# Attention probabilities transposed in 32x32 blocks by VectorE and moved by DMA, and two phases joined

**Profiler page.** The page is one execution under the profiler, slowest core; times in us unless marked ns, Lnnn a source line. Parts: engine busy times, 40 slices in busy tenths (PEclk is TensorE's granted clock), DMA queues, the critical chain, the costliest instruction groups (busy, mean ns, idle before and its releaser), DMA issues. The chain is left out here.

```text
span 1936.1 us, 37052 instructions
## 1 busy us (share of the span) xinstructions
PE 1777.9 (92%) x11631; PEld 1321.4 (68%) x11650; DVE 1303.0 (67%) x4474; ACT 1210.6 (63%) x3351; POOL 533.1 (28%) x839
## 2 busy tenths in 40 slices
PE   5999999999999999959999979999999667999887
PEld 4788888888888888836666656777676235787444
DVE  5666666666666666633323268888887699899786
ACT  3555556555655556622232169989999678786897
POOL 6322212221122221121000043344332322343454
PEclk9999999999999999979999999999999898999999
DMA  8200000000000000023000000000000000000011
GB/s 208 30 1 2 0 1 0 1 0 1 0 0 1 0 1 0 1 78 152 0 1 1 0 1 2 0 0 0 0 0 1 1 1 1 1 1 1 12 39 39
DMA packets 17213, 27.96 MB, mean 14 GB/s; under 512 B 3024, under 2 KB 13904, under 8 KB 16720
## 3 DMA queue, kind: packets, MB, share of 16 engines
q1 hardware_dynamic: 15568, 22.53, 3.3%
q0 software_dynamic: 1536, 4.20, 1.7%
HBM read 22.52 MB, written 4.19 MB: 14 GB/s over the span
## 5 line engine op out<-in xcount | busy, mean ns | idle before, releaser
L505 ACT ACTIVATE t_pr<-t_sm,t_nmx 128x256 f32<-128x256 f32 x512 | 253.2, 496 | 88.8 <-DVE t_nmx L366 88.8
L366 DVE CUSTOM_DVE_ANT_0 t_sm<-t_ring,t_mask 128x256 f32<-128x256 f32 x512 | 181.5, 420 | 150.0 <-issue 99.8
L258 PE MATMUL t_ring<-t_xT,t_wqk 128*128 128x256 f32 x1024 | 233.7, 382 | 0.7 <-ACT t_xT L522 0.7
L514 ACT ACTIVATE t_at<-t_ring,t_bv 128x256 f32<-128x256 f32 x128 | 53.7, 471 | 255.7 <-PE t_ring L303 255.7
L258 PEld LDWEIGHTS t_ring<-t_xT,t_wqk 128*128 128x128 f32 x1024 | 191.1, 192 | 24.8 <-ACT t_xT L522 1.1
L902 ACT ACTIVATE m_hid<-m_psH,m_bias 128x512 f32<-128x512 f32 x64 | 44.0, 687 | 177.1 <-PE m_psH L824 177.1
L383 DVE TENSOR_SCALAR t_pr<-t_pr,t_rsu 128x256 f32<-128x256 f32 x512 | 146.9, 350 | 4.5
L1600 ACT ACTIVATE r_pr<-r_sm,r_nmx 128x256 f32<-128x256 f32 x256 | 130.4, 509 | 14.3 <-DVE r_nmx L1474 14.3
L824 PE MATMUL m_psH<-m_xT,m_w 128*128 128x512 f32 x256 | 124.2, 609 | 7.9 <-ACT m_xT L894 7.9
L528 ACT ACTIVATE t_pT<-t_ring 128x512 f32<-128x512 f32 x256 | 129.3, 582 | 0.0
L278 PE MATMUL t_ring<-t_qk 64*128 64x256 f32 x1024 | 128.1, 389 | 0.8 <-DVE t_qk L375 0.8
(11 more groups left out here) (315 smaller groups left out, 3994.3 us busy)
## 6 DMA issues: line engine op xcount, KB each, us to landing
out_dram<-b_res SPq DMA_DIRECT2D x16, 256.0 KB, 2.1
m_w<-in_mlp_W_dram SPq DMA_DIRECT2D x2, 1024.0 KB, 6.2
m_braw<-in_ter_w_dram SPq DMA_DIRECT2D x2, 1024.0 KB, 14.2
t_tokb<-in_tok_x_dram SPq DMA_DIRECT2D x1, 1920.0 KB, 13.2
t_wqk<-in_tok_Wq_dram SPq DMA_DIRECT2D x4, 256.0 KB, 4.3
t_wqk<-in_tok_Wk_dram SPq DMA_DIRECT2D x4, 256.0 KB, 5.2
t_wv<-in_tok_Wv_dram SPq DMA_DIRECT2D x4, 256.0 KB, 5.9
t_wo<-in_tok_Wo_dram SPq DMA_DIRECT2D x1, 1024.0 KB, 8.2
```

The costliest lines, as they stand in the source:

```text
L258: m = pe.matmul(out[:, j * T:(j + 1) * T], wqk[:, u, j, k, i * P:(i + 1) * P], xT[:, k, :], start=(k == 0), stop=(k == KB - 1))
L366: m = dve.tensor_tensor_reduce(sm[:, i, j, :], ps_in[:, t * T:(t + 1) * T], mask[:, par, t, :], -1.0, UNSET, ALU.add, ALU.min, nmx[:, i, j ...
L505: m = nc.scalar.activation(pr[:, par, i, j, :], sm[:, i, j, :], ACT.Exp, bias=nmx[:, i, j:j + 1], scale=-1.0, accum_out=su[:, i, j:j + 1])
```

**Timings so far.**

| | before |
|---|---|
| time, median of 3 | 1937.13 us (1936.81 to 1937.76) |
| the profiled execution | 1937.85 us, span 1936.1 us |
| busy over the span | PE 1777.9 us (92%), DVE 1303.0 (67%), ACT 1210.6 (63%), POOL 533.1 (28%) |
| mean granted TensorE clock | 0.974 |
| token attention | from about 30 to 847 us |
| token MLP, first transposes | at 863.6 us |

**Task.**

```python
x = emb[tokens] + pos_emb[jnp.arange(s)][None, :, :]
x = layer_norm(x, ln1_g, ln1_b)                # 16 batches, 256 tokens, width 256
Q, K, V = ...                                  # x @ W + b, 16 heads of 64
logits = jnp.einsum('bnsd,bntd->bnst', Q, K) / math.sqrt(D_HEAD)
logits = logits + causal[None, None, :, :] + pad_mask[:, None, None, :]
probs = jax.nn.softmax(logits, axis=-1)
attn = jnp.einsum('bnst,bntd->bnsd', probs, V)
attn_out = attn.transpose(0, 2, 1, 3).reshape(b, s, N_HEADS * D_HEAD) @ Wo + bo
x = x + layer_norm(attn_out, ln2_g, ln2_b)
h = jax.nn.gelu(layer_norm(x, ln3_g, ln3_b) @ W1 + b1, approximate=False)
x = x + (h @ W2 + b2)
...
```

**Modification.** All but the last two steps no longer transpose the probabilities on TensorE. VectorE transposes 32x32 blocks into a staging tile (`st`), and SyncE issues 16 DMAs a step, each of which moves a 32-partition group of blocks to the partitions where it belongs (`pT`). The values product comes two steps behind the scores instead of one, and the output projection three. VectorE normalises and turns the step before, after the masks of the present one. The key half of the projections' evacuation goes from VectorE to ScalarE, and the addition of the positions from VectorE to GpSimd. Without the transposes the query and key projections get banks 5 and 6. The attention and the token MLP share one block: the MLP's weights are loaded, and its first normalisation and transposes are done, before the attention's end. Code that was only indented anew is left out.

```diff
-    ROOMS += [("T%d.%d" % (step, i), bank) for i, bank in enumerate((6, 0, 1, 5))]
-    ROOMS += [("QK%d.%d" % (step, i), 2 + i) for i in range(2)]
+    ROOMS += [("T%d.%d" % (step, i), bank) for i, bank in enumerate((5, 6, 0, 1) if step else (2, 3, 5, 6))] if step in (0, DOUBLES - 1) else []
+    ROOMS += [("QK%d.%d" % (step, i), 5 + i) for i in range(2)]
...
+            def moves(s):
+
+                u, par = s % DOUBLES, s % 2
+                sp.wait_ge(turned, 2 * s + 2)
+                if s > 1:
+                    bank, n = booked("PV%d" % u, s // DOUBLES)
+                    sp.wait_ge(full[bank], n)
+                for g in range(QB):
+                    for j in range(QB):
+                        sp.dma_start(pT[j * 32:(j + 1) * 32, par, :, g, :], st[g * 32:(g + 1) * 32, par, :, j, :]
+                                     ).then_inc(moved[u], 16)
...
+            def pv(b, u, turn, at_step, turned_by=None):
...
+                    need(pe, moved[u], 16 * MOVES * (b + 1))
+                out, done = claim("PV%d" % at_step, turn)
+                for i in range(2):
+                    for k in range(NT):
                         for h in range(HP):
+                            c = i * P + h * DH
+                            m = pe.matmul(out[h * DH:(h + 1) * DH, i * T:(i + 1) * T], vs[:, u, k, c:c + DH],
+                                          pT[:, u % 2, k, :, c:c + DH].rearrange("p g (t a) -> p t g a", a=32),
+                                          start=(k == 0), stop=(k == NT - 1), skip_group_check=True)
+                m.then_inc(done, 1)
...
+            def batch(b, par, first, final):
+                for u in range(DOUBLES):
+                    last_step = u == DOUBLES - 1
+                    scores(b, u)
+                    if last_step and not final:
+                        x_transposes(b + 1)
+                    v_proj(b, u, first)
+                    if not last_step:
+                        qk_proj(b, u + 1, b, u, first)
+                    elif not final:
+                        qk_proj(b + 1, 0, b, u, False)
+                    else:
+                        p_transposes(B * DOUBLES - 2, 0, b, u)
...
+                        out_proj(b if last_step else b - 1, (u - 3) % DOUBLES, turn, step_)
+                    if not first or u > 1:
+                        inside, v = two_before(b, u)
+                        pv(inside, v, b, u)
...
+            def turn_blocks(b, u):
+
+                s, par = b * DOUBLES + u, u % 2
+                if not isinstance(b, int) or s > 1:
+                    inside, v = two_before(b, u)
+                    need(dve, moved[v], 16 * MOVES * (inside + 1))
+                for i in range(2):
+                    dve.wait_ge(pn_ready, 2 * s + i + 1)
+                    dve.transpose(st[:, par, :, :, i * P:(i + 1) * P].rearrange("p k j (h a) -> p h (k j) a", a=32),
+                                  pr[:, par, i, :, :].rearrange("p h (c a) -> p h c a", a=32)).then_inc(turned, 1)
...
+                    masked(b, u, par, 0)
+                    masked(b, u, par, 1)
+                    if last_step and not first:
+                        tail_stats(b - 1)
+                    if not first or u > 0:
+                        inside, v = before(b, u)
+                        normalise(inside * DOUBLES + v, v % 2)
+                        if not (final and last_step):
+                            turn_blocks(inside, v)
+                    if not last_step:
+                        q_evac(u + 1, b, u)
+                    elif not final:
+                        q_evac(0, b, u)
...
-        phase(token_attention, part("tok_"), H)
...
-            phase(token_mlp, part("mlp_"), H, ins, k, kr)
+            k, kr = phase(token_phases, part("tok_"), part("mlp_"), H, ins, ctx, rotary)
```

More of the change, by code:

```diff
@@ L91, in bookings @@
         for name, bank in ROOMS:
[L92 to L95, removed]
+            ahead, behind = name in NEXT_ROOMS, name in ("PV0", "PV1")
+            if name[:2] in PE_TURNED:
+                if turn != PE_TURNED[name[:2]]:
+                    continue
+            elif turn == -1 and not ahead or turn == B and not behind or turn == 0 and behind or turn == B - 1 and ahead:
                 continue
@@ new lines, in tensor, with claim, settled, x_transposes @@
+        def tensor(pe, lead):
+            def claim(name, turn):
+                bank, n = booked(name, turn)
+                need(pe, free[bank], n - 1)
+                return ring[bank], full[bank]
+            def settled(name, turn):
+                bank, n = booked(name, turn)
+                need(pe, free[bank], n)
+            def x_transposes(b):
+                need(pe, x1_ready, b + 1)
+                out, done = claim("XT", b - 1)
+                for t in range(NT):
+                    for k in range(KB):
+                        m = pe.transpose(out[:, k * T + t * P:k * T + t * P + P], x1[:, t, k * P:(k + 1) * P],
+                                         ident[:, :])
+                m.then_inc(done, 1)
+            def qk_proj(b, u, turn, at_step, first):
+                settled("XT", b - 1)
+                if first:
+                    pe.wait_ge(qk_loaded[u], 32)
+                for j in range(2):
+                    out, done = claim("QK%d.%d" % (at_step, j), turn)
+                    for i in range(2):
+                        for k in range(KB):
+                            m = pe.matmul(out[:, i * T:(i + 1) * T], wqk[:, u, j, k, i * P:(i + 1) * P], xT[:, k, :],
@@ L307, in out_proj @@
[L307 to L311, removed]
-                        for t in range(NT):
-                            m = pe.matmul(psO[:, t * D:(t + 1) * D], at[:, i, t * P:(t + 1) * P], wo[:, 2 * u + i, :],
-                                          start=(u == 0 and i == 0 and t == 0), stop=(u == DOUBLES - 1 and i == 1),
-                                          skip_group_check=True)
-                    if u == DOUBLES - 1:
-                        m.then_inc(wo_done, 1)
@@ new lines, in v_proj, with scores @@
+            def v_proj(b, u, first):
+                if first:
+                    pe.wait_ge(v_loaded[u], 16)
+                out, done = claim("V%d" % u, b)
+                for t in range(NT):
+                    for k in range(KB):
+                        m = pe.matmul(out[:, t * 2 * P:(t + 1) * 2 * P], xT[:, k, t * P:(t + 1) * P], wv[:, u, k, :],
+                                      start=(k == 0), stop=(k == KB - 1))
+                m.then_inc(done, 1)
+            def scores(b, u):
+                for i in range(2):
+                    if i == 0:
+                        for j in range(2):
+                            settled("QK%d.%d" % (before(b, u)[1], j), before(b, u)[0])
+                    outs = [claim("S%d.%d" % (u, 2 * i + h), b) for h in range(HP)]
+                    for t in range(NT):
+                        for h in range(HP):
+                            m = pe.matmul(outs[h][0][:, t * T:(t + 1) * T], qk[h * DH:(h + 1) * DH, i, 0, t * P:(t + 1) * P],
+                                          qk[h * DH:(h + 1) * DH, i, 1, :], start=True, stop=True)
+                            if t == NT - 1:
+                                m.then_inc(outs[h][1], 1)
@@ new lines, in p_transposes @@
+            def p_transposes(s, par, turn, at_step):
+                for i in range(2):
+                    need(pe, pn_ready, 2 * s + i + 1)
+                    for h in range(HP):
+                        out, done = claim("T%d.%d" % (at_step, 2 * i + h), turn)
+                        lanes = out[:, :].rearrange("p (c t a) -> p c t a", t=NT, a=32)
+                        for t in range(NT):
+                            for k in range(NT):
+                                m = pe.transpose(lanes[:, k * QB:(k + 1) * QB, t, :],
+                                                 pr[:, par, i, h * NT + t, k * P:(k + 1) * P], ident[:, :])
+                        m.then_inc(done, 1)
@@ new lines, in out_proj @@
+            def out_proj(b, u, turn, at_step):
+                settled("PV%d" % at_step, turn)
+                if u == 0:
+                    need(pe, ao_read, b)
+                for i in range(2):
+                    for t in range(NT):
+                        m = pe.matmul(psO[:, t * D:(t + 1) * D], at[:, i, t * P:(t + 1) * P], wo[:, 2 * u + i, :],
+                                      start=(u == 0 and i == 0 and t == 0), stop=(u == DOUBLES - 1 and i == 1),
+                                      skip_group_check=True)
+                if u == DOUBLES - 1:
+                    m.then_inc(wo_done, 1)
@@ new lines, in tensor, with vector, emptied, masked @@
+            pe.wait_ge(consts, 2)
+            x_transposes(0)
+            qk_proj(0, 0, -1, DOUBLES - 1, True)
+            batches(pe, batch)
+            out_proj(B - 1, 1, B - 1, 3)
+            pv(B - 1, 2, B, 0, (B - 1, 3))
```

(268 more changed lines are left out.)

1054 lines of the change are left out of this document (381 added, 673 removed).

**Effect.** The edit saved 3.1% of the run time.

The change takes the kernel from 1937.02 to 1876.59 us (medians), a ratio of 0.9689 with a 95% interval of 0.9672 to 0.9706: 60 us less. The profiled execution of after has a span of 1874.9 us, against 1936.1.

What follows compares the result with a forecast made beforehand. The prediction took TensorE to pace the attention: 1937 - 118 (transposes) + 25 (loss in the steps) - 25 (joined phases) + 5 (longer drain) = 1824 us, range 1790 to 1880.

Steps and rivals of the forecast that it cites:

- What bounds the attention, and the sign: Attention phase: TensorE sets the pace, busy all 300 of 300 us; faster by over 0.2% given 0.92.
- The transposes' worth: Attention steps on TensorE: 16 probability transposes fewer, 1.91 us a step, 62 steps, 118 us; a step 10.8 us at best.
- The loss: Attention steps: VectorE's added work makes a loop of about 10.5 us, 12 with output statistics; allowed 0.4 a step, 25 in all.
- VectorE's order: Attention step: masks, normalise, turn, then the query evacuation that the next scores need; a loop of about 10.5 us.
- the moves were taken to land in time: SyncE, attention: 16 moves a step take 7.5 us and land shortly before their values product, two steps behind.
- the price of 0.47: SyncE, attention: each of the 16 moves a step issues in about 0.47 us, 7.5 us together.
- ScalarE stays out of the way: Attention: ScalarE loses the transposes' evacuations and takes over the key half, so it does not hold the steps.
- The joined phases: Between last output projection (846.6) and first MLP product (870.0): 23 us, first eight matmuls 6.62; 25 us saved.
- the longer drain: Counted against the joining of attention and MLP: 5 us lost.
- The way to the other side: Moves issue at 0.9 us or more, 16 take 14.5, SyncE paces steps over 14; about 2000 us; slower given 0.07.
- the 1.35 us that the 512-element addition had suggested: VectorE, attention: turning 1,024 elements estimated at 1.35 us from a 512-element add of 680 ns; 2.7 us a step.

**Why the prediction was right in its sign and 53 us too low.**

The main cause of the result: TensorE paced the attention, and 16 transposes fewer shorten a step without waits from 12.66 to 10.92 us. The mean step stayed at 11.70 us, mostly because the moves that replace the transposes close a loop over two steps around TensorE, through 16 DMA issues on SyncE at 0.65 us each. With half as many moves a step took 11.24 us and the kernel 1847.9 us in place of 1876.6; with half the bytes in the same number of moves it took 1869.7.

The measured time lies 3.4 us below the upper end of the range (1790 to 1880). No term of the sum led to that end, and two of the losses below stood in no term, so that the range held it is in part luck. Of the 53 us, about 18 are the start, 15 a copy that the transposes had covered, 10 the transposes' worth, 3 the loss through the moves and 3 the joining.

- **What bounds the attention, and the sign: right.** TensorE was busy for 300 of 300 us, and taking work from it paid: 61.9 us over 59 steps.
- **The transposes' worth, forecast at 1.91 us a step, 118 us in all: slightly too high.** That was their busy time. Steps without waits differ by 1.74 us, 108 us for 62 steps: in the timeline before, the group of transposes starts at 410.33 us, lasts 1.91, and the next group starts at 412.08, 0.16 ahead of its end.
- **The loss, forecast at 0.4 us a step over 10.8, 25 us in all: the cause was wrong, and the size near by luck.** It was laid to VectorE's order, with the query evacuation last, and the moves were taken to land in time, at 0.47 us an issue. The steps measured 11.70, that is 0.9 over 10.8: 0.46 through the moves (11.70 with all of them, 11.24 with half), 0.24 through the copy of the next point, and 0.17 by which the transposes were worth less than 1.91. VectorE's order did not hold the next scores: with the query evacuation ahead of the turn the kernel took 1908.3 us, 31.7 more. It does set when the moves begin. Where the loop binds, it is scores, masks, output statistics, normalise and turn (10.9 us from 408.30), 16 issues and landing (11.85) and the values product (1.88): 24.6 us for two steps, where without the wait for the moves TensorE takes 23.2; two thirds of the waits for the moves (16.3 of 24.2 us in the 59 steps) stand behind the steps with the output statistics. The step of the working that failed is the price of an issue. A move between partitions took 0.65 us with its gap; the price of 0.47 came from loads out of HBM. At 0.47 the sixteenth move would have landed at about 428.7 us (an estimate: 419.19 + 16 x 0.47 + 2.0), ahead of TensorE, which was ready for it at 429.7. Two queues for the issues, or the statistics behind the turn, were not tried.
- **A loss that was not in the sum: the copy that the transposes covered.** The prediction held that ScalarE stays out of the way. A batch's last step took 1.41 us more than its neighbour, where it had been 0.39 before, and TensorE now waits 0.78 us in it for ScalarE's copy of the transposed activations, with half the moves as with all. Over 15 batches the 1.02 us more are 15 us. That the transposes had covered the copy is read from the order of the matmuls, not tried.
- **A second loss that was not in the sum: the start, 17.9 us.** The prediction counted the position addition only as relief for VectorE. On GpSimd it stands behind 30 gathers until 56.95 us, VectorE waits 23.4 us for it and TensorE 26.1 for VectorE. With the second batch's addition back on VectorE that wait shrank to 2.5 us, but the first values product then waited 15.3 us for the first moves, the first nine of which held SyncE for 2.02 us each in the median, and the kernel took 1870.6 us: 6.0 less. Loading the MLP's weights late as well took off 3.6 more (1867.1, on another chip that ran the kernel before 1.2 us faster), and alone nothing (1877.0).
- **The joined phases, forecast at 25 us less 5 for the longer drain: nearly right.** From the last scores to the MLP's first product it went from 42.6 to 27.6 us, and 2.3 us more came after, where the first eight matmuls took 3.61 us in place of 6.62 at a granted clock of 1.00: 17 us. This is read from the two timelines; no run joined the phases alone.
- **The way to the other side, issues of 0.9 us or more and about 2000 us: the mechanism was there in part.** The issues cost more than the loads had shown, but at 0.65 us they did not pace the steps alone; SyncE still waited 69 us of 600 for the turns.

**What to carry to other kernels.**

When work goes from the pacing engine to a chain of other engines and DMA, walk the loop that closes through it, with the waits that it crosses, and divide it by the steps that it spans; a chain in which no engine is busy all the time can still be the pace. Before two steps are shown as the loop, see that the pacing engine waits in them. Price a DMA issue by one of the same kind, and count issues before bytes. Before an operation is taken out of an in-order engine's queue or moved into another, look at what it covered in the one (here a copy) and what stands ahead of it in the other (here 30 gathers).

**What was not expected of the hardware.**

- An issue on SyncE took 597 ns for a move of 64 KB between partition groups of SBUF, 430 to 470 ns for most loads from HBM, and hardly depended on the bytes: 591 ns with 32 KB.
- A move landed after 2.0 us in the steady steps, but after 7.5 us in the median beside the gathers, which had 80% of the DMA engines' time at the start of the run with the second batch's addition on VectorE. There the first nine issues also held SyncE for 2.02 us each (median); with the MLP's weights loaded late, 0.60.
- With the queries evacuated before the turn, the granted clock went to its lower level behind waits of TensorE of 2.06 and 2.08 us for the moves; in the steady steps of the change, whose waits were at most 1.6 us, it stayed at 1.00.
- VectorE turned 128 x 1,024 float32 elements in 32x32 blocks in 1.22 us, less than the 1.35 us that the 512-element addition had suggested.
